# Front of a gated-delta and ternary-FFN layer: five queue places of three engines changed

## The edit

On VectorE, absum(0) goes away (ScalarE does it, behind absum(2)); the sums of chunk 0's and 1's gates go ahead of their reciprocals; state(0) goes ahead of chunk 1's chain, resid(0) ahead of masks(1), and state(1) from ahead of mean_var(6) to behind norm2(0). On ScalarE, oT(1) goes between the two batches of z(4)'s copies and apply(5) ahead of absum(6); absum(6), absum(7) and absum(8) each come one place later against evacuations, copies and applies, and guess2(1) goes ahead of v(5)'s copy. `ABS_ACT_DONE` holds the counts of ScalarE's sums that the two sum_up wait for: 7 and 9, not 6 and 8.

```diff
--- before.py
+++ after.py
@@ -165,7 +165,7 @@
         stored = sem("stored")
         abs_done, abs_summed, sums_spread = sem("abs_done"), sem("abs_summed"), sem("sums_spread")
         ABS = (slice(0, 2), slice(2, 3))
-        ABS_ACT, ABS_ACT_DONE = (3, 4, 2, 5, 6, 7, 8, 9), (6, 8)
+        ABS_ACT, ABS_ACT_DONE = (3, 4, 2, 0, 5, 6, 7, 8, 9), (7, 9)
         rounded12 = sem("rounded12")
         pool_rounded12, pool_rounded3 = sem("pool_rounded12"), sem("pool_rounded3")
         quantised12, quantised3 = sem("quantised12"), sem("quantised3")
@@ -808,13 +808,14 @@
                 nc.scalar.activation(xn[:, c % 2, 0, :], tile(c, 0), ACT.Identity, scale=rs[:, c, 0:1],
                                      bias=shift[:, c:c + 1]).then_inc(xn0_ready, 1)
 
-            def zcopy(c):
+            def zcopy(c, batches=range(B)):
                 act.wait_ge(proj_done, c + 1)
                 z = z_bank(c)[:, :].rearrange("p (a b n) -> p a b n", a=2, b=B)
-                for b in range(B):
+                for b in batches:
                     nc.scalar.activation(query_beta(c)[half(b), :, :], z[0:K, :, b, :], ACT.Copy)
                     copied = nc.scalar.activation(key_decay(c)[half(b), :, :], z[K:2 * K, :, b, :], ACT.Copy)
-                copied.then_inc(z_copied, 1)
+                if b == B - 1:
+                    copied.then_inc(z_copied, 1)
 
             def exps(c):
                 s = scratch(c)
@@ -927,23 +928,25 @@
             evacuate_T(4)
             exps(3)
             absum(2)
+            absum(0)
             attn("gt", 1)
             absum(5)
             vcopy(3)
+            apply(5)
+            zcopy(4, (0,))
+            attn("oT", 1)
+            zcopy(4, (1,))
+            evacuate_T(5)
             absum(6)
-            apply(5)
-            zcopy(4)
-            attn("oT", 1)
-            evacuate_T(5)
+            vcopy(4)
             absum(7)
-            vcopy(4)
+            apply(6)
             absum(8)
-            apply(6)
             zcopy(5)
             evacuate_T(6)
             attn("xhi", 0)
+            guess2(1)
             vcopy(5)
-            guess2(1)
             apply(7)
             sign12(0)
             zcopy(6)
@@ -1163,12 +1166,18 @@
                 nc.vector.tensor_scalar(xn[:, c % 2, 1, :], tile(c, 1), mv[:, c, 1, 0:1], rs[:, c, 1:2],
                                         ALU.subtract, ALU.mult).then_inc(xn1_ready, 1)
 
-            def gates(c):
+            def gate_sums(c):
                 s = scratch(c)
                 dve.wait_ge(z_ready, c + 1)
                 nc.vector.tensor_scalar(s.u_1, s.e_d, 1.0, -1.0, ALU.add, ALU.add).then_inc(u_ready, 1)
                 link(nc.vector.tensor_scalar(s.e_b, s.e_b, 1.0, None, ALU.add))
-                nc.vector.reciprocal(kept(c, 3, 4), s.e_b).then_inc(beta_ready, 1)
+
+            def beta(c):
+                nc.vector.reciprocal(kept(c, 3, 4), scratch(c).e_b).then_inc(beta_ready, 1)
+
+            def gates(c):
+                gate_sums(c)
+                beta(c)
 
             def absum(i):
 
@@ -1327,28 +1336,29 @@
             mean_var(2)
             evacuate_second(1)
             quick_stats(3)
+            gate_sums(0)
             apply(2)
-            gates(0)
+            beta(0)
             quick_apply(3, (0,))
             evacuate_second(2)
             quick_apply(3, (1,))
             mean_var(4)
+            gate_sums(1)
             attn("chain0", 0)
             attn("chain1", 0)
-            gates(1)
-            absum(0)
+            beta(1)
             attn("masks", 0)
             apply(4)
             mean_var(5)
+            attn("state", 0)
             attn("chain0", 1)
             attn("chain1", 1)
-            attn("state", 0)
+            attn("resid", 0)
             attn("masks", 1)
-            attn("resid", 0)
             apply(5)
-            attn("state", 1)
             mean_var(6)
             attn("norm2", 0)
+            attn("state", 1)
             link(absum(1))
             apply(6)
             attn("resid", 1)
```

## The program it belongs to

```python
# x: (2, 1024, 512); K = 64, V = 128; FFN 512 -> 1408 -> 512
def attn(x):                                   # x is layer-normed
    q, k, v = x @ Wq, x @ Wk, x @ Wv
    beta, delta = sigmoid(x @ Wb + bb), softplus(x @ Wd + bd)
    # over the 1024 steps t, for each batch:
    S = beta_t[:, None] * S + delta_t[:, None] * outer(k_t, v_t)
    o_t = q_t @ S
    return o @ Wo
def quantize(w):
    return clip(round(w / (mean(abs(w)) + 1e-8)), -1, 1)
def ffn(x):                                    # x is layer-normed
    return (sigmoid(x @ quantize(w1).T) * (x @ quantize(w2).T)) @ quantize(w3).T
x = x + attn(layernorm(x))
x = x + ffn(layernorm(x))
```

## Where the time went without the edit

| what | value |
|---|---|
| time, median of 3 runs | 313.66 us (313.56 to 313.8) |
| the profiled execution | 312.81 us, span 311.0 us |
| TensorE busy | 304.1 us, 98% of the span |
| VectorE / ScalarE / GpSimd busy | 254.7 / 186.3 / 183.0 us |
| TensorE's waits over 0.1 us, 25 to 72 us | 0.7 on the scores (VectorE), 0.5 on oT (ScalarE), 0.2 on a DMA |
| TensorE's named waits after 70 us | 0.4 and 0.2 us |
| VectorE's absum(0), 27.76 us into the span | 1.56 us |

### Profiler output for the unedited kernel

How to read it: one execution, slowest core, us unless ns; L and a number is a source line. 1 busy time by engine, 2 the same in 40 slices (tenths; PEclk the granted TensorE clock), 3 DMA queues, 4 the chain that set the end, 5 groups by cost and what they waited for, 6 DMA issues and landing times.

```text
span 311.0 us, 7350 instructions
## 1 busy us (share of the span) xinstructions
PE 304.1 (98%) x2604; PEld 216.7 (70%) x2604; DVE 254.7 (82%) x555; ACT 186.3 (60%) x414; POOL 183.0 (59%) x424
## 2 busy tenths in 40 slices
PE   7999899999999999999999999999999999999996
PEld 5999669974545444478788644788876448888885
DVE  6889889899989999999788979497677845459985
ACT  3678896979886463636556444365655405776450
POOL 7298705489990486995475896753467302755400
PEclk9999999999999999999999999999999999999999
DMA  7999910575874407530000049100000790000003
GB/s 188 381 386 393 404 45 2 67 137 104 136 104 84 70 13 139 101 120 2 2 4 1 2 89 214 70 2 2 3 2 0 109 231 34 3 0 2 3 0 135
DMA packets 55412, 29.43 MB, mean 95 GB/s; under 512 B 46800, under 2 KB 48336, under 8 KB 55376
## 3 DMA queue, kind: packets, MB, share of 16 engines
q1 hardware_dynamic: 55056, 28.97, 36.9%
q10 hardware_dynamic: 320, 0.00, 0.1%
HBM read 13.89 MB, written 4.19 MB: 58 GB/s over the span
## 4 chain that ended last, share of the span: by engine, by line
PE 69%; DVE 16%; POOL 7%; issue 5%; ACT 2%; DVEq 0%; POOLq 0%; ACTq 0%
PE ffn L1885 23%; PE pd L1885 8%; PE ffn L1771 7%; PE pd L1800 6%; PE ffn L1800 6%; PE lev L1693 3%; PE lev L1814 3%; DVE X L1204 2%; PE ffn L1603 2%; PE pd L1628 2%; PE lev L1651 2%; DVE sc L1266 2%; DVE abs_part L1177 1%; PE oc L1814 1%; PE oc L1677 1%
## 5 line engine op out<-in xcount | busy, mean ns | idle before, releaser
L1885 PE MATMUL ffn<-w_nat,w12T 128*128 128x256 f16 x468 | 63.7, 273 | 0.2 <-DVE q L1450 0.2
L1885 PEld LDWEIGHTS ffn<-w_nat,w12T 128*128 128x128 f16 x468 | 45.0, 98 | 10.7 <-issue 2.6
L696 POOL TENSOR_TENSOR xnT<-xnT,q 128x256 f32<-128x256 f32 x28 | 21.9, 781 | 37.3 <-ACT xnT L1029 25.1
L1771 PE MATMUL ffn<-w_nat,w12T 128*128 128x512 f16 x176 | 39.3, 379 | 0.3 <-DMA w_nat<-x_all 0.2
L1800 PE MATMUL ffn<-w3T,w_nat 128*128 128x512 f16 x176 | 38.6, 379 | 0.0
L1885 PE MATMUL ffn<-w_nat 128*128 128x256 f16 x216 | 32.5, 273 | 0.0
L1800 PEld LDWEIGHTS ffn<-w3T,w_nat 128*128 128x128 f16 x176 | 17.2, 98 | 20.7 <-issue 0.6
L1771 PEld LDWEIGHTS ffn<-w_nat,w12T 128*128 128x128 f16 x176 | 16.8, 98 | 21.1 <-issue 1.9
L1450 DVE SCALAR_TENSOR_TENSOR q<-ffn,w_nat 128x256 f32<-128x256 f32 x33 | 14.0, 423 | 17.4 <-PE ffn L1885 17.1
L1885 PE MATMUL pd<-w_nat 128*128 128x256 f16 x180 | 27.0, 273 | 0.0
L1603 PE MATMUL ffn<-xnT,w_proj 128*128 128x256 f32 x112 | 25.8, 383 | 0.0
(11 more groups left out here) (243 smaller groups left out, 716.2 us busy)
## 6 DMA issues: line engine op xcount, KB each, us to landing
x_sb<-in_L_attn_x_dram SPq DMA_DIRECT2D x16, 256.0 KB, 7.3
out_dram<-x_sb SPq DMA_DIRECT2D x15, 256.0 KB, 2.6
w_nat<-in_L_ffn_w_dram SPq DMA_DIRECT2D x2, 1536.0 KB, 13.0
w_nat<-in_L_ffn_w_dram SPq DMA_DIRECT2D x2, 1408.0 KB, 14.4
w_nat<-in_L_ffn_w_dram SPq DMA_DIRECT2D x2, 1280.0 KB, 14.0
w_proj<-in_L_attn_Wv_dram SPq DMA_DIRECT2D x1, 256.0 KB, 5.1
wo<-in_L_attn_Wo_dram SPq DMA_DIRECT2D x1, 256.0 KB, 13.7
out_dram<-x_sb SPq DMA_DIRECT2D x2, 128.0 KB, 1.7
```

Source lines behind the costliest of these rows:

```text
L696: nc.gpsimd.tensor_tensor(hid_f32(g, u)[:, HP:2 * HP], sig[:, u % 2, HP:2 * HP], up[:, u % 2, HP:2 * HP], ALU.mult).then_inc(pool_hid, 1)
L1771: done = nc.tensor.matmul(bank[n % 3][:, :], w12T[:, a * DT + t, u * P:(u + 1) * P], xT(g)[:, part, t, :], start=t == 0 and part == 0, sto ...
L1885: done = nc.tensor.matmul(out[:, 0:HP], weights[:, t, u * P:(u + 1) * P], tokens[:, part, t, :], start=first and t == 0 and part == 0, sto ...
```

## Forecast, written ahead of the run

Up to about 71 us TensorE's program order was taken to set the end, so only its own waits count. The late front's +0.6 and ScalarE's +0.3 made +0.9 us, taken as 0.85: 314.5 us, range 313.7 to 315.1.

## Timing with the edit

New time over old: 1.0042, so close to no change.

The changed kernel took 314.38 us (median of 17, 313.87 to 316.1), the kernel before 313.33 us (median of 17, 313.03 to 313.87); the ratio is 1.0042, 95% interval 1.0029 to 1.0056. This ratio is close to that of the means (314.72 and 313.39 us, 1.3 us apart); the medians lie 1.05 us apart. The profiled execution took 314.37 us with a span of 312.4 us against 311.0. The times of the changed kernel lie in two clusters: 12 with a mean granted clock of 0.999 to 1.0, from 313.87 to 314.70 us (median 314.24), and 5 with a mean clock of 0.995, from 315.63 to 316.1 us (median 315.82). The kernel before has only one, at clock 1.0. The diff moves items in the queues of two engines, VectorE and ScalarE; the program order of TensorE and GpSimd stays as it was.

The account below looks back on a forecast made before the run.

Parts of the forecast that it names:

- Direction: Whole kernel: slower by over 0.2%, chance 0.66; within 0.2%, 0.24; faster by over 0.2%, 0.10.
- the late state: On VectorE, state(1) behind mean_var(6) and norm2(0): wo(1) starts at 45.95, not 45.32, the front 0.6 us late.
- The way to the other side: On VectorE, state(1) by about 45.2, statistics and masks faster beside idle GpSimd; wo(1) follows turn(5) closely, 313.1 us.
- The gain in front: TensorE up to o(1) and turn(5): without the 1.56 us weight sum, about 0.75 us sooner, using its 0.71 us wait.
- ScalarE's extra weight sum: Before z(5)'s copies: these and z(6)'s evacuation lag another 0.45 us, some 0.2 of it slack on TensorE; 0.3 lost.
- The sum: Whole kernel: late front +0.6 and ScalarE +0.3 make +0.9 us, taken as 0.85, as a little may be caught.

Follow-up runs that it names:

- A kernel with the same wait (1.86 us): Changed kernel with mean_var(6) and absum(1) exchanged on VectorE, so state(1) stands behind absum(1) and norm2(0): 314.21 us against 313.53, ratio 1.0039.
- the three kernels with a wait of 1.8 to 1.9 us: Changed kernel, 314.38 us; it with ScalarE's order after chunk 5's evacuation put back, 314.06 us; it with mean_var(6) and absum(1) exchanged, 314.21 us.
- the two with 3.0 and 3.5 us: Kernel before with state(1) moved behind norm2(0), 317.75 us; changed kernel with absum(1) also ahead of state(1), 317.43 us.

## Afterwards

### Why the prediction was right, and what it had left out

**The main cause** of the slowdown is one move: VectorE's update of the carried state for chunk 1 was put behind the statistics of chunk 6 and those of chunk 0's second norm, about 3 us of work, and the Wo product of chunk 1 on TensorE waits for that update. In the profile this product waits 1.83 us for the state, where it had waited 0.45 us for another operand. With this update alone put back, everything else of the change kept, the kernel took 312.04 us against 313.26 before (ratio 0.9961), and the product had no wait.

**Direction and the late state: right.** The prediction had the product start 0.6 us later than before, at 45.95 us. It started at 46.52 in an execution that ran 0.44 us late from the beginning, so at 46.08 net. The way to the other side that the prediction named, faster statistics and masks, did not come: the two sets of statistics took 2.98 us before (44.91 to 47.89) and after (42.72 to 45.70). The chain of reasoning was to follow VectorE's queue item by item from the end of the masks, with durations from the trace before, and to see that the last operand to arrive changes from ScalarE's to VectorE's.

**The gain in front: right, but fragile.** It was said that without the 1.56 us weight sum TensorE would use only its 0.71 us wait, and that the front up to chunk 1's scores would come 0.75 us sooner; 0.63 was measured there net of the start; of the 0.77 gained at chunk 0's scores a part was lost at the next recurrence product, which waits 0.28 us for VectorE's chain of factors. It was not said that this needs a second part of the change. With the weight sum moved alone the kernel took 313.31 us against 313.53 (ratio 0.9993, interval 0.9984 to 1.0001): the wait had only gone on to the next recurrence product, since VectorE stood idle 0.67 us for GpSimd's factors and chunk 0's state update came behind the chain of factors. With that update ahead of the chain as well, it took 312.65 against 313.34 (ratio 0.9981).

**ScalarE's extra weight sum: right in kind, its size hardly resolved.** The prediction gave 0.3 us net to the one weight sum more that delays the copies of chunk 5's projection, and through them chunk 6's projection on TensorE. With that sum moved back alone, the executions at full clock had a median of 314.06 us, against 314.24 of the changed kernel: 0.2 us. The profiles agree: from the Wo product to chunk 6's projection the shift grew by 0.20 us. Beside the state update put back, the same edit changed 0.1 us (311.94 against 312.04), which is within the noise.

**The sum, and some luck in the total.** Predicted were 0.6 + 0.3, taken as 0.85 us net. At full clock the changed kernel's median is 314.24 us against 313.33, so 0.9 us. That the total of 314.5 lies only 0.1 us from the measured median of 314.38 is partly luck: the prediction added its 0.85 to 313.66, the median of three executions, while the 17 executions timed beside the changed kernel, these three among them, gave 313.33; and the executions at a lower clock, which it did not have, raise the measured median from 314.24 to 314.38. Nothing was made good later: the shift of 1.4 us seen in the profiles where the front ends is still 1.4 at the end of the span.

**Left out: the clock.** The measured ratio of the means, 1.0042, is 1.3 us and not 0.9, because 5 of 17 executions have a mean granted clock of 0.995 and a median 1.6 us higher (315.82 against 314.24); 5/17 of 1.6 us is 0.5 us. The kernel before has no such execution. The prediction priced the wait at its own length alone.

A kernel with the same wait (1.86 us), of which such an execution was profiled, shows the granted clock at 0.50, that is 1.2 GHz, from just behind the end of the wait for about 3.4 us, and the product behind it takes 3.61 us and not 1.96. It is not a load that comes late: in that kernel nothing ahead of the state update reads the last loads, the update came no later in that execution (30.8 us behind chunk 1's projection) than in the changed kernel's at full clock (30.9), and still 3 of its 10 executions had the low clock. Of the three kernels with a wait of 1.8 to 1.9 us, 10 of 38 executions had it; of the two with 3.0 and 3.5 us, 7 of 8; of the 15 executions of kernels with the state update put back, which have no wait there, none. With the wait filled with 13 products that nobody reads, TensorE's wait was 0.40 us and none of 16 executions had the low clock, while the product started about as late (31.4 and 31.6 us behind chunk 1's projection, against 31.7). At a rate of 10 in 38, none in 15 or in 16 would come by chance about once in a hundred times. But the filled kernel was not faster: its ratios to the kernel before are 1.0043 and 1.0044, against 1.0042 of the changed one, so that what the lower clock costs was not won back in this way. Some of its executions are longer for a cause that is not known.

The Trainium skill, "TensorE: Matmul & The Clock Gate", section "Part 1: The HAM clock gate (the "warmup" mystery)", says that a gate passes half or all of the clock's pulses depending on how busy TensorE has been, and that the point at which the clock rises at the start of work differs from run to run. The trace agrees on the first (0.50 or 1.00 wherever a stretch lies wholly at one level). The second is said of the rise and not of a fall; that the fall comes in 10 of 38 executions would fit a chance of the same kind, but no run here tests it.

**What stays open.** In one set of the kernel with the filled wait, three of 11 executions had spans of 313.2 to 313.6 us at clock 0.999 to 1.0, where seven others had 311.8 to 312.3, and one took 317.02 us with a span of only 312.4. They did not come back in five more, and none was profiled. Their cause is not known; by their mean clocks it is hardly a fall of the clock. Among the moves that were not run alone are the earlier place of the copy of the recurrence's output for chunk 1 and that of chunk 0's residual.

**The version that beats both.** With the state update back in its place (and, with no measurable effect of their own beside it, the two weight sums of ScalarE back in their old places and the gates undivided) the kernel takes 311.85 to 312.04 us, 1.2 to 1.5 us below its kernel before and 2.2 us or more below the changed one. The rest of the change, then, is a gain of 0.4%. The Trainium skill, "Perfetto Trace Analysis", section "Optimization Strategy", advises to find the gaps on the engine that limits the kernel and what it waits for in them, and to make that start sooner or end faster; here the moves whose gain was measured, the weight sum and the state update of chunk 0, are on what releases such waits, as is the copy of the recurrence's output for chunk 1, whose 0.5 us was read from the waits only.

### What to carry to other kernels

When items of an in-order queue are moved, list for each consumer all its releasers with the times at which each will come, not only the one named in the profile: here one operand's copy was made 1.2 us earlier (44.88 to 43.70) and the other's update 1.6 us later (44.07 to 45.70), as read from two profiles of which the second runs 0.44 us late, and the operand that comes last decides. A freed wait is worth what the next wait lets through, so test the parts of a reordering alone and in pairs. On an engine that is nearly always busy, price a new wait of the lengths seen here at its length plus the chance of a slower clock behind it: about 1.6 us in a quarter of the executions at 1.8 to 1.9 us of wait, and 1.7 us or more in 7 of 8 at 3.0 to 3.5 us. Filling such a wait with idle products kept the clock but gained no time.

### What the runs showed of the hardware that was not expected

A wait of 1.8 to 1.9 us of TensorE between long busy stretches was enough for the mean granted clock to be lower in 10 of 38 executions; in the one that was profiled the clock was at half for about 3.4 us. With 3.0 to 3.5 us it was lower in 7 of 8. With 13 products of 256 columns (1.58 us) inside the wait it was so in none of 16, with no gain in time.

The first products of an execution do not always take the same time: the 24 products in front that nobody reads (there to warm TensorE up) took 4.57 us in the profile before and 5.30 us in the one after, with an unchanged order on TensorE and a granted clock recorded as 1.00 in both, and the executions differ by 0.44 us at z(1) already. Why is not known. Shifts of some tenths between two profiles are to be read against such a start.
